# Layer 0 of an interaction tower three chunks ahead, W2's loads regrouped, and the pair remainders on VectorE

### Which function is being tuned?

```python
e = jnp.stack([tbl_f[ids[:, f]] for f in range(39)], axis=1)      # 512 x 39 x 16
x0 = h = e
for W, b in ((W0, b0), (W1, b1), (W2, b2)):                       # W: 200 x 39 x (39, 200, 200)
    z = jnp.einsum('bfd,bgd,ofg->bod', x0, h, W) + b[None, :, None]
    h = jax.nn.relu(z)
    xs.append(h)
z = jnp.sum(jnp.concatenate(xs, axis=1), axis=2)                  # 512 x 600
h = jnp.concatenate([z, dense_ctx], axis=1)
h = jnp.maximum(h @ W_top1 + b_top1, 0.0)
h = jnp.maximum(h @ W_top2 + b_top2, 0.0)
y = h @ W_top3
```

### What was edited?

Layer 0 runs three chunks ahead of layer 1, and its store, load and products move with it. `rest_out` is called on VectorE, after q = 9 in layer 1 and q = 7 in layer 2. W2's first six loads are queued ahead of the work of the step `NCH - 3`, and the store and load of a later chunk stand behind group 15 of W2, not 8. ScalarE rounds the hidden vector ahead of the pairs. Its core:

```diff
             def ahead(c, u):
-                if has(c + 3):
-                    store_x0t(c + 3, 1 - u)
+                if has(c + 4):
+                    store_x0t(c + 4, u)
                 if c >= 1:
                     store_z1t(c - 1, 1 - u)
+                if has(c + 4):
+                    load_far(c + 4, u)
                 if has(c + 3):
-                    load_far(c + 3, 1 - u)
-                if has(c + 2):
-                    store_z0t(c + 2, u)
-                    load_h1(c + 2, u)
+                    store_z0t(c + 3, 1 - u)
+                    load_h1(c + 3, 1 - u)
...
-            for c in range(NCH - 2):
+            for c in range(NCH - 3):
                 ahead(c, c % 2)

             for k in range(NOG):
                 load_out(w2, b2, 1, k)
             for g in range(NSLOT - NOG):
                 load_group(w2, 1, g)
+            ahead(NCH - 3, 1)
...
-                if g == 8:
+                if g == 15:
                     store_z1t(NCH - 2, 0)
                     load_h(NCH + 2, 0)
...
 # GpSimd, layer 1
-                rest_out(pool, nc.gpsimd, c + 1, (c + 1) % 2)
                 if c >= 1:
                     sum12(1, c - 1, c - 1)
+                if has(c + 4):
+                    product0(pool, nc.gpsimd, c + 4)
                 if has(c + 3):
-                    product0(pool, nc.gpsimd, c + 3)
-                if has(c + 2):
-                    sum0(c + 2)
-                if has(c + 3):
-                    rest0(pool, nc.gpsimd, c + 3)
+                    sum0(c + 3)
+                if has(c + 4):
+                    rest0(pool, nc.gpsimd, c + 4)
...
 # GpSimd, layer 2
                 hidden_lo(NCH + c + 1, 1 - u)
-                rest_out(pool, nc.gpsimd, NCH + c + 1, 1 - u)
...
 # ScalarE
+                hidden_hi(c + 1, 1 - u)
                 pairs_hi(c + 1, 1 - u)
-                hidden_hi(c + 1, 1 - u)
...
 # VectorE, layer 1
-                    if q == 6 and has(c + 2):
-                        z0_add(c + 2)
-                    if q == 8 and has(c + 2):
-                        turn0(c + 2, u)
+                    elif q == 6 and has(c + 3):
+                        z0_add(c + 3)
+                    elif q == 8 and has(c + 3):
+                        turn0(c + 3, 1 - u)
+                    if q == 9:
+                        rest_out(dve, nc.vector, c + 1, 1 - u)
...
 # VectorE, layer 2
                 def between(q):
+                    if q == 7 and not final:
+                        rest_out(dve, nc.vector, n + 1, 1 - u)
...
 # TensorE, layer 1
-                    if q == 1 and has(c + 3):
-                        turn_x0(c + 3, 1 - u)
...
-                    if q == 4 and has(c + 2):
-                        layer0(c + 2)
+                    if q == 1 and has(c + 4):
+                        turn_x0(c + 4, u)
...
+                    elif q == 4 and has(c + 3):
+                        layer0(c + 3)
```

More of the change, by code:

```diff
@@ L429, in load_h @@
             def load_h(n, u):
-                if isinstance(n, int):
-                    sp.wait_ge(hT_lo, 2 * (n - 1))
-                wait(sp, po_lo_done, n - 1)
+                sp.wait_ge(hT_lo, 2 * (n - 1))
+                sp.wait_ge(po_lo_done, n - 1)
                 read_h(n, n - NCH, u)
@@ L440, in load_h1 @@
                 wait(sp, po_lo_done, i - 1)
+                wait(sp, hT_lo, 2 * (i - 1))
                 read_h(i, i, u)
             def ahead(c, u):
-                if has(c + 3):
-                    store_x0t(c + 3, 1 - u)
+                if has(c + 4):
+                    store_x0t(c + 4, u)
                 if c >= 1:
                     store_z1t(c - 1, 1 - u)
+                if has(c + 4):
+                    load_far(c + 4, u)
                 if has(c + 3):
-                    load_far(c + 3, 1 - u)
-                if has(c + 2):
-                    store_z0t(c + 2, u)
-                    load_h1(c + 2, u)
+                    store_z0t(c + 3, 1 - u)
+                    load_h1(c + 3, 1 - u)
             for k in range(NOG):
@@ L473, in _ @@
             load_h1(0, 0)
+            store_x0t(3, 1)
+            load_far(3, 1)
             store_z0t(1, 1)
             load_h1(1, 1)
-            for c in range(NCH - 2):
+            store_z0t(2, 0)
+            load_h1(2, 0)
+            for c in range(NCH - 3):
                 ahead(c, c % 2)
@@ L502, in _ @@
                 sp.wait_ge(z1t_stored[u], 64 * (NCH // 2))
-            load_h(NCH + 4, 0)
-            load_h(NCH + 5, 1)
-            over_pairs(sp, NCH + 6, 2 * NCH, load_h)
+            for n in range(NCH + 4, 2 * NCH):
+                load_h(n, n % 2)
             sp.wait_ge(top_act, 7)
@@ L555, in _ @@
             sum0(1)
-            steps = 12
+            product0(pool, nc.gpsimd, 3)
+            sum0(2)
+            rest0(pool, nc.gpsimd, 3)
+            steps = 11
             for c in range(NCH - 1):
@@ L585, in _ @@
             product_out(pool, nc.gpsimd, NCH, 0)
-            rest_out(pool, nc.gpsimd, NCH, 0)
             split_w2(0, NOG + 7)
@@ L591, in _ @@
             split_w2(NOG + 7, NOG + 10)
-            rest_out(pool, nc.gpsimd, NCH + 1, 1)
             split_w2(NOG + 10, NOG + 15)
@@ L597, in _ @@
             split_w2(NOG + 15, NSEQ)
-            rest_out(pool, nc.gpsimd, NCH + 2, 0)
             hidden_lo(NCH + 2, 0)
@@ L704, in step1 @@
                 u = c % 2
-                if has(c + 3):
-                    take_near(c + 3, 1 - u)
+                if has(c + 4):
+                    take_near(c + 4, u)
                 if c >= 1:
                     relu12(c - 1)
+                hidden_hi(c + 1, 1 - u)
                 pairs_hi(c + 1, 1 - u)
-                hidden_hi(c + 1, 1 - u)
-                if has(c + 2):
-                    take_z0(c + 2)
-                    relu0(c + 2)
+                if has(c + 3):
+                    take_z0(c + 3)
+                    relu0(c + 3)
+                if has(c + 5):
+                    take_chunk(c + 5)
                 if has(c + 4):
-                    take_chunk(c + 4)
-                if has(c + 3):
-                    product_hi(c + 3, 1 - u)
+                    product_hi(c + 4, u)
                 take_zo(c + 1, 1 - u)
@@ L721, in step2 @@
                 relu12(NCH + c - 1)
+                hidden_hi(NCH + c + 1, 1 - u)
                 pairs_hi(NCH + c + 1, 1 - u)
-                hidden_hi(NCH + c + 1, 1 - u)
                 take_zo(NCH + c + 1, 1 - u)
@@ L735, in _ @@
             relu0(0)
+            take_chunk(3)
             product_hi(1, 1)
-            take_chunk(3)
+            take_near(3, 1)
             take_z0(1)
@@ L741, in _ @@
             pairs_hi(0, 0)
+            take_chunk(4)
             product_hi(2, 0)
+            take_z0(2)
             take_zo(0, 0)
+            relu0(2)
+            product_hi(3, 1)
             for c in range(NCH - 2):
@@ L862, in between @@
                         turn1(c - 1, 1 - u)
-                    if q == 6 and has(c + 2):
-                        z0_add(c + 2)
-                    if q == 8 and has(c + 2):
-                        turn0(c + 2, u)
+                    if isinstance(c, int) and c == 0:
+                        if q == 4:
+                            z0_add(2)
+                        if q == 6:
+                            turn0(2, 0)
+                        if q == 11:
+                            z0_add(3)
+                        if q == 13:
+                            turn0(3, 1)
+                    elif q == 6 and has(c + 3):
[4 more added lines that the diff above has]
+                        rest_out(dve, nc.vector, c + 1, 1 - u)
                     if q == 12:
@@ L926, in between_closing @@
                     turn1(NCH - 3, 1)
+                    rest_out(dve, nc.vector, NCH - 1, 1)
+                if q == 16:
+                    rest_out(dve, nc.vector, NCH, 0)
+                if q == 31:
+                    rest_out(dve, nc.vector, NCH + 1, 1)
                 if q == 6:
@@ L936, in between_opening @@
                     take_x0(NCH + 1, 1, 1)
+                if q == 20:
+                    rest_out(dve, nc.vector, NCH + 2, 0)
                 if q == 27:
@@ L994, in step1 @@
                 for q in range(NY):
-                    if q == 1 and has(c + 3):
-                        turn_x0(c + 3, 1 - u)
-                    if q == 4 and isinstance(c, int) and c == 0:
-                        outer(0)
-                    if q == 4 and has(c + 2):
-                        layer0(c + 2)
+                    if q == 1 and has(c + 4):
+                        turn_x0(c + 4, u)
+                    if isinstance(c, int) and c == 0:
+                        if q == 2:
+                            layer0(2)
+                        if q == 4:
+                            outer(0)
+                        if q == 9:
+                            layer0(3)
+                    elif q == 4 and has(c + 3):
```

(2 more changed lines are left out.)

### What did one profiled run look like?

How to read it: one execution, slowest core, us unless ns; L and a number is a source line. 1 busy time by engine, 2 the same in 40 slices (tenths; PEclk the granted TensorE clock), 3 DMA queues, 4 the chain that set the end, 5 groups by cost and what they waited for, 6 DMA issues and landing times.

```text
span 2585.7 us, 45858 instructions
## 1 busy us (share of the span) xinstructions
PE 2416.5 (93%) x11792; PEld 2103.8 (81%) x11792; DVE 1941.3 (75%) x5521; ACT 534.9 (21%) x1188; POOL 1411.7 (55%) x1015
## 2 busy tenths in 40 slices
PE   0799999999999999999998699999999999999999
PEld 0688888878888878888887588888888888888885
DVE  4577777677776777877776888888888888888884
ACT  4222222222222222222222211111111111111111
POOL 6467766677757677566665543444434443444330
PEclk9999999999999999999999899999999999999999
DMA  6333333333333233333335522221222212221210
GB/s 175 71 72 71 71 71 76 67 73 71 72 83 71 62 78 65 80 79 78 78 79 122 135 46 46 49 49 43 43 49 49 46 41 47 49 49 40 46 37 1
DMA packets 422061, 169.76 MB, mean 66 GB/s; under 512 B 145922, under 2 KB 421392, under 8 KB 422009
## 3 DMA queue, kind: packets, MB, share of 16 engines
q1 hardware_dynamic: 417017, 167.96, 28.8%
q0 software_dynamic: 4992, 1.29, 0.6%
HBM read 149.95 MB, written 19.17 MB: 65 GB/s over the span
## 4 chain that ended last, share of the span: by engine, by line
PE 72%; POOL 9%; DMA 6%; issue 5%; SPq 4%; DVE 3%; ACT 0%; DVEq 0%; POOLq 0%; ACTq 0%
PE y_ps L987 14%; PE y_ps L988 13%; PE y_ps L990 13%; PE y_ps L989 13%; PE zo_ps L974 9%; DMA area<-z_turned 4%; PE zo_ps L975 4%; POOL area L524 3%; POOL po_lo L324 2%; PE z_ps L963 2%; POOL area L320 2%; DVE acc L847 2%; DMA z_turned<-z_turn 1%; PE z_ps L964 1%; SPq L408 1%
## 5 line engine op out<-in xcount | busy, mean ns | idle before, releaser
L847 DVE SCALAR_TENSOR_TENSOR acc<-y_ps,x,acc 128x200 f32<-128x200 f32 x4736 | 1647.8, 416 | 522.5 <-PE y_ps L990 498.2
L987 PE MATMUL y_ps<-w_hi,hT 128*128 128x500 f32 (+1 forms) x2048 | 802.1, 392 | 24.7 <-DVE acc L847 21.1
L988 PE MATMUL y_ps<-w_hi,hT 128*128 128x500 f32 (+1 forms) x2048 | 787.4, 384 | 0.0
L990 PE MATMUL y_ps<-w_st,hT 126*128 126x500 f32 (+1 forms) x2048 | 786.5, 384 | 0.0
L989 PE MATMUL y_ps<-w_lo,hT 128*128 128x500 f32 (+1 forms) x2048 | 785.8, 384 | 0.0
L320 POOL TENSOR_TENSOR area<-area,near_out 117x1280 f32<-117x1280 f32 x127 | 375.2, 2954 | 243.9 <-DMA area<-z_turned 243.7
L974 PE MATMUL zo_ps<-w_out,po_hi 117*128 117x400 f32 (+1 forms) x1280 | 415.0, 384 | 67.7 <-POOL po_lo L324 67.7
L530 POOL TENSOR_TENSOR hT<-h_raw,hT 128x128 fp32r<-128x128 f32 x128 | 59.4, 464 | 753.3 <-ACT hT L688 753.3
L987 PEld LDWEIGHTS y_ps<-w_hi,hT 128*128 128x128 f32 x2048 | 390.9, 191 | 93.2 <-DVE acc L847 25.4
L989 PEld LDWEIGHTS y_ps<-w_lo,hT 128*128 128x128 f32 x2048 | 385.6, 188 | 70.6
L990 PEld LDWEIGHTS y_ps<-w_st,hT 126*128 126x128 f32 x2048 | 385.9, 188 | 69.7
(11 more groups left out here) (89 smaller groups left out, 1305.9 us busy)
## 6 DMA issues: line engine op xcount, KB each, us to landing
area<-z_turned SPq DMA_DIRECT2D x384, 195.0 KB
area<-x_turned SPq DMA_DIRECT2D x64, 409.5 KB
z_turned<-z_turn SPq DMA_DIRECT2D x512, 28.0 KB, 1.6
h_raw<-z_turned SPq DMA_DIRECT2D x128, 64.0 KB
h_raw<-z_turned SPq DMA_DIRECT2D x384, 21.0 KB
area<-w_dram SPq DMA_DIRECT2D x38, 200.0 KB
near_out<-x_turned SPq DMA_DIRECT2D x128, 58.5 KB
area<-w_dram SPq DMA_DIRECT2D x114, 65.6 KB
```

Source lines behind the costliest of these rows:

```text
L847: nc.vector.scalar_tensor_tensor(out=to, in0=part, scalar=scale, in1=to if f >= 2 else zo_sb[:, u, f * O:(f + 1) * O], op0=ALU.mult, op1=A ...
L987: nc.tensor.matmul(y, hT[:, u, 0, :], w_hi[:, cols], start=True, stop=False)
L988: nc.tensor.matmul(y, hT[:, u, 1, :], w_hi[:, cols], start=False, stop=False)
L990: nc.tensor.matmul(y, hT[0:RS, u, 2, :], w_st[0:RS, cols], start=False, stop=True).then_inc(y_done, 1)
```

### How long did it take before?

| | |
|---|---|
| median of 3 runs | 2585.46 us (2580.26 to 2593.83) |
| profiled execution | 2587.47 us, its span 2585.7 us |
| TensorE busy | 2416.5 us, 93% |
| VectorE busy | 1941.3 us, 75% |
| GpSimd busy | 1411.7 us, 55% |
| ScalarE busy | 534.9 us, 21% |
| granted TensorE clock, mean | 0.982 |
| share of the chain that ended last | TensorE 72%, GpSimd 9%, DMA 6% |

### Faster or slower?

New time over old: 1.0246, so slower.

The changed kernel takes 2652.28 us (median of 4 runs, 2651.58 to 2653.28) against 2589.64 us before (2580.26 to 2597.63): a ratio of 1.0246, 95% interval 1.0224 to 1.0269. It is slower by 63 us. Its profiled span is 2651.5 us, against 2585.7.

A forecast was written before the change was run, and what follows sets the result against it. The prediction took TensorE to bound layer 1. Its terms summed as 2585 - 90 (old waits) + 80 (new wait) + 40 (meeting) - 20 (between layers) + 5 (start) = 2600 us, range 2552 to 2648.

The forecast's parts named there:

- The waits for the remainder on GpSimd would go: Layer 1: TensorE's waits for the pair remainder on GpSimd, and the 0.97 clock beside them, go; 90 us won.
- The new wait behind the tenth half: Layer 1: VectorE's remainder ends at 1127.1, TensorE is ready at 1125.83; 1.3 us in some 62 steps, 80 us lost.
- Meeting the layer-0 product on GpSimd: Layer 1: GpSimd's layer-0 product, if before VectorE's remainder, costs another 1 us in half the steps or more, 40 us.
- Between the layers: From layer 1 to layer 2: earlier W2 loads take most of the 8.03 us wait and shorten others; 20 us won.
- The start: Start of the kernel: the change costs some 5 us there.
- Layer 2 unchanged: Layer 2 stays: VectorE idles 2.7 us a step there, and its remainder ends before the outer product.
- The other side named: Layer 1: layer-0 product arrives after the remainder has begun, nothing collides, clock recovers; about 2560 us; faster given 0.34.

### Why the prediction had the direction and missed the size

The measured cause first: the pair remainder of layer 1, moved to VectorE behind its tenth half, makes TensorE wait 1.7 us before the outer product in every step. The place alone makes 1.15 us of that. The rest comes from GpSimd's layer-0 product, which is running each time the remainder begins and holds it up, and the longer waits are followed by falls of the clock. A step of layer 1 without gathers of the embedding tables went from 19.4 to 22.0 us, one with gathers stayed at 21.8, so layer 1 lost 61 of the 66 us by which the span grew. With the remainder after the fourth half instead, all else as changed, the kernel took 2559.5 us instead of 2652.3; with GpSimd's pair product held until VectorE had copied x0 as well, 2496.1, and a step took 19.31 us, with no wait in it.

The forecast was 2600 us (2552 to 2648). The terms of its sum, held against the steps of chunks 4 to 59, cut from the traces by VectorE's copies of x0:

- **The waits for the remainder on GpSimd would go, with the lost clock beside them, 90 us.** They went. Steps with gathers stood 2.5 us above 19.31 before; over these 56 steps all of it is 83 us. With the remainder back on GpSimd and layer 0 kept three chunks ahead, no step of that stretch waited for it.
- **The new wait behind the tenth half, 1.3 us in 62 steps, 80 us.** Right. With the layer-0 product held until the remainder is done, the wait is 1.15 us and a step 1.39 us above 19.31: 78 us over 56 steps.
- **Meeting the layer-0 product on GpSimd, 1 us in half the steps or more, 40 us.** This is the step that failed, by its size. Holding the product alone won 70 us (2652.3 to 2582.3), 66 of them in these steps. The meeting came in all 56 steps, not half. It lengthened the wait by 0.55 us, 31 us in all, and it cost another 35 us with the clock: 75 us with the granted clock at the lower of its two levels with it, none without it. The forecast gave the 90 us back for old waits and their clock and charged the new waits without clock, though the rows showed 0.97 where TensorE waited and 1.00 where it did not. The stretch from 1100 to 1340 us, which had 1.00, now has 0.97.
- **Between the layers, 20 us won.** 7.5 us. The longest wait there, 8.03 us, went, but another of 6.4 us is there, and the remainder of chunk 63 took 4.17 us on VectorE and held TensorE for 3.8. Which part of the change to W2's loads won what was not isolated; with the remainder of layer 1 alone moved and these loads as before, this stretch (chunks 60 to 68) took 174.1 us, against 178.3 before and 170.8 after.
- **The start, 5 us lost.** 13.0 us. The trace after has more time at the lower clock level there (30 against 14 us from the copy of chunk 0 to that of chunk 4) and more layer-0 work ahead of the early halves; this was not taken apart by a run.
- **Layer 2 unchanged.** Right: 17.15 us a step in both, though VectorE has the remainder there too. It stands after the eighth half, runs beside nothing of GpSimd's, and the outer product comes after it has ended.

By measured sizes the sum is -83 + 78 + 66 - 7.5 + 13 - 1 = +65.5 us, against 65.8 us between the two spans. It must close, as all terms are differences of the same traces; what the runs add is how the 144 us above 19.31 part into place and meeting. The meeting alone does not carry the time out of the range: with 66 us for 40 the forecast would be 2626. The gain between the layers (12.5 us too large), the loss at the start (8 too small) and the old waits (7 too large) all missed the same way. The direction was held only weakly: the forecast's own difference, 0.6%, lay well inside its range.

The other side named (nothing meets, the clock recovers, 2560 us) can be held against the kernel with the product held away, 2582.3 us. The clock did recover; 13 of the 22 us between the two are the smaller gain between the layers, 7 the smaller gain from the old waits.

Three rivals fell. That VectorE's added load costs: the same load after the fourth half is 93 us faster. That layer 0 three chunks ahead costs: without it, with the remainder alone moved, the kernel took 2696.1 us, slower still. That the place alone costs: it is 1.39 of the 2.6 us by which a step stands above 19.31.

### What carries over to other kernels?

Before a piece of work moves to another engine, lay its start, its duration and the start of what waits for it side by side within one step: here a remainder of 1.5 us ended 1.15 us after TensorE was ready for it, and TensorE waited in every step though VectorE was busy only 77% of the time. Then look at what the neighbour runs at that moment, since VectorE's remainders and copies of x0 and GpSimd's products and sums were held up for whole operations here. Making GpSimd's layer-0 product wait for the remainder won 70 us, and making its pair product wait for the copy of x0, once the remainder stood early, won 63 us. And a transfer that arrives earlier lets its consumer start earlier, which can land it on something else: with the pairs a chunk early, GpSimd's pair product met the copy of x0.

### What did the runs show of the hardware that was not expected?

Short waits went with lost clock, and slightly shorter ones did not. With 1.15 us of idle TensorE in every step of 20.70 us (the layer-0 product held until the remainder was done), the granted clock stayed at 2.4 GHz through 56 steps. In the changed kernel, with one wait of 1.20 to 2.56 us in every step, it fell to 1.2 GHz 22 times in 56 steps, 75 us together; each fall came 0.3 to 1.7 us after the end of a wait of 1.56 to 2.56 us, though not each of the 32 waits of that length was followed by one. The Trainium skill tells of the two levels, and of waits for data that bring the lower one, in TensorE: Matmul & The Clock Gate, section "HAM oscillation — how this bites in real kernels"; these traces agree on both levels.

VectorE and GpSimd held each other up, in both directions. VectorE's remainder, 1.49 us alone, took 2.04 us in the mean in the 56 steps and ended 1.345 to 1.355 us after the layer-0 product that was running when it began. GpSimd's sum of 128x200, 0.62 us when alone, took 1.87 us at 1125.84 in the changed kernel, while VectorE's remainder ran. Small operations lose most for their size: with the remainder back on GpSimd, the copy of 39 columns, 0.17 us alone, took 2.25 us behind a product of 2.93 us. Other operations of VectorE showed none of it. Its additions with one input in PSUM took 0.42 us each in the changed kernel, and its transposes of 128x224 took 0.40 us, beside GpSimd's products or without them.
